# Products of a zero tile on TensorE in three waits of a fused transformer layer

### What does this kernel compute?

```python
def reference(x, ...):
    xn = layernorm(x)
    # attention
    q = (xn @ Wq + bq).reshape(B, S, H, Dh)
    latent = xn @ Wl + bl
    k = (latent @ Wk + bk).reshape(B, S, H, Dh)
    v = (latent @ Wv + bv).reshape(B, S, H, Dh)
    attn = softmax(einsum('bihd,bjhd->bhij', q, k) * SCALE)
    a = einsum('bhij,bjhd->bihd', attn, v).reshape(B, S, D) @ Wo + bo
    # feed-forward: 8 heads, two sub-keys of 32, the best 4 of each
    f = (xn @ fWq + fbq).reshape(B, S, 8, 32)
    f = batchnorm(f) * gamma + beta              # mean and variance over all tokens
    s0, s1 = l2norm(f[..., :16]) @ k0.T, l2norm(f[..., 16:]) @ k1.T
    top_s, idx = top16(all sums of the top 4 of s0 and of s1)
    w = softmax(top_s)
    y = einsum(up[idx], gelu(down[idx] @ xn) * w)
    return x + a + y
```

### What does the change do?

VectorE first sets 128 x 64 float32 of `onT`, a tile that isn't used until much later, to zero; read as bf16 it is a 128 x 128 zero tile. TensorE gets a function that multiplies this tile with itself, repeated to 512 columns, n times into a PSUM bank that holds nothing of use at that point. It is called with 10 at the start, with 5 ahead of the first `turn_x`, with 4 behind it, and with 4 ahead of the `sj` of each of slots 12, 13 and 14, where slot 12 first waits until VectorE has read `psO`. The results are never read.

```diff
+        zeros = onT[:, 0:P // 2].bitcast(BF16)
...
+            def keep_warm(n, bank):
+
+                for _ in range(n):
+                    mm(bank, zeros, zeros.unsqueeze(1).to_broadcast([P, 4, P]), start=True, stop=True)
+
+            pe.wait_ge(s["zeros"], 1)
+            keep_warm(10, psF[0])
             pe.wait_ge(s["w0"], NW0)
             mm(psW[0:L, 0:P], wl_sb[:, :], ident, start=True, stop=True).then_inc(s["wl"], 1)
             pe.wait_ge(s["wl_ev"], 1)
...
             last.then_inc(s["wkv"], 1)
+            keep_warm(5, psF[0])
             turn_x(0)
+            keep_warm(4, psF[0])
             pe.wait_ge(s["w"], NW)
             pe.wait_ge(s["wkv_ev"], 1)
...
                     last.then_inc(s["rnT"], 1)
+                if LAG + 1 <= slot <= LAG + 3:
+
+                    if slot == LAG + 1:
+                        pe.wait_ge(s["rn"], 1)
+                    keep_warm(4, psO)
                 n = slot - LAG
                 if n >= 0:
                     sj(n)
...
             step = [0]
+            V.memset(onT[:, 0:P // 2], 0.0).then_inc(s["zeros"], 1)
             V.memset(eps[:, :], LN_EPS).then_inc(s["eps"], 1)
```

More of the change, by code:

```diff
@@ L177, in program @@
         names = (
-            "w0 w w2 eps stats aggr std rstd nm xn xT xnT vzero vzero2 vone kone pad pad2 "
+            "w0 w w2 zeros eps stats aggr std rstd nm xn xT xnT vzero vzero2 vone kone pad pad2 "
             "wl wl_ev wkv wkv_ev q q_ev k k_ev v v_ev f f_ev f_st "
```

### What did one profiled run look like?

How to read it: one execution, slowest core, us unless ns; L and a number is a source line. 1 busy time by engine, 2 the same in 40 slices (tenths; PEclk the granted TensorE clock), 3 DMA queues, 4 the chain that set the end, 5 groups by cost and what they waited for, 6 DMA issues and landing times.

```text
span 348.3 us, 9625 instructions
## 1 busy us (share of the span) xinstructions
PE 311.8 (90%) x3024; PEld 168.1 (48%) x3024; DVE 320.7 (92%) x1393; ACT 265.2 (76%) x446; POOL 274.0 (79%) x527
## 2 busy tenths in 40 slices
PE   3898997976999999999999989999999999998886
PEld 2455554332445554545454545454544545555445
DVE  6599989989999999999999999999999999999681
ACT  3699995978687877787768686868677787878781
POOL 6288885835869898989898989888898989898930
PEclk9999999996999999999999999999999999999999
DMA  4765666217121112213030303030303030000001
GB/s 122 212 172 138 175 179 179 75 53 128 37 63 48 47 51 60 78 34 93 18 91 22 108 3 109 2 108 5 108 19 92 19 92 20 3 20 1 19 17 30
DMA packets 45886, 24.81 MB, mean 71 GB/s; under 512 B 5452, under 2 KB 45708, under 8 KB 45836
## 3 DMA queue, kind: packets, MB, share of 16 engines
q1 hardware_dynamic: 45836, 24.20, 25.9%
HBM read 15.54 MB, written 8.39 MB: 69 GB/s over the span
## 4 chain that ended last, share of the span: by engine, by line
PE 63%; ACT 17%; DVE 9%; issue 8%; POOL 1%; ACTq 0%; POOLq 0%; DVEq 0%
PE bank L690 13%; PE SJ L670 9%; PE bank L716 9%; PE bank L709 9%; PE SI L629 6%; ACT Eb L449 5%; PE bank L744 3%; ACT s_sb L410 3%; PE SJ L779 2%; ACT onT L432 2%; PE bank L745 2%; ACT fwq_in L456 2%; PE bank L736 2%; PE bank L646 1%; ACT fqT L328 1%
## 5 line engine op out<-in xcount | busy, mean ns | idle before, releaser
L1002 DVE TENSOR_REDUCE negm<-SI 128x4 f32<-128x1024 f32 x128 | 153.2, 1208 | 1.0 <-PE SI L629 1.0
L449 ACT ACTIVATE Eb<-SJ 128x1024 f32<-128x1024 f32 x117 | 119.2, 1019 | 10.3 <-PE SJ L670 10.2
L690 PE MATMUL bank<-Eb,vhat 128*18 128x256 f32 x1024 | 68.7, 386 | 0.9 <-ACT Osb L488 0.9
L670 PE MATMUL SJ<-QS,KS 50*128 50x256 bf16 x484 | 48.2, 278 | 10.3 <-ACT Eb L449 9.8
L1305 POOL TENSOR_TENSOR prod<-r_sb,a 128x1024 f32<-128x1024 f32 x28 | 53.5, 1910 | 0.0
L629 PE MATMUL SI<-KS,QS 48*128 48x256 bf16 x512 | 50.6, 277 | 1.8 <-DVE negm L1002 1.8
L1028 DVE MAX8 top<-s_sb 128x8 f32<-128x32 f32 x480 | 47.6, 177 | 2.9 <-ACT s_sb L410 0.8
L1052 DVE MATCH_REPLACE8 r_sb<-top,s_sb 128x36 f32<-128x36 f32 x240 | 40.5, 181 | 0.0
L690 PEld LDWEIGHTS bank<-Eb,vhat 128*18 128x18 f32 x1024 | 24.2, 98 | 26.8 <-issue 13.7
L629 PEld LDWEIGHTS SI<-KS,QS 48*128 48x128 bf16 x512 | 18.7, 95 | 35.2 <-issue 21.1
L716 PE MATMUL bank<-cst,prod 128*128 128x128 f32 x240 | 32.4, 278 | 3.3 <-ACT s_sb L410 3.3
(11 more groups left out here) (213 smaller groups left out, 622.5 us busy)
## 6 DMA issues: line engine op xcount, KB each, us to landing
qk_parts<-parts SPq DMA_DIRECT2D x48, 128.0 KB, 2.4
QS<-qk_parts SPq DMA_DIRECT2D x32, 96.0 KB
KS<-qk_parts SPq DMA_DIRECT2D x32, 96.0 KB
x_sb<-L_attn_x SPq DMA_DIRECT2D x8, 256.0 KB, 3.4
QS<-qk_parts SPq DMA_DIRECT2D x32, 64.0 KB
KS<-qk_parts SPq DMA_DIRECT2D x32, 64.0 KB
out<-ysb SPq DMA_DIRECT2D x16, 128.0 KB, 2.3
QS<-qk_parts SPq DMA_DIRECT2D x32, 32.0 KB
```

Source lines behind the costliest of these rows:

```text
L449: A(Eb[:, n % 4, :], SJ[:, :], ACT.Exp).then_inc(s["ex"], 1)
L670: last = mm(second(n)[:, (e * BT + t) * S:(e * BT + t + 1) * S], KS[r, b % RING, pr, t * P:(t + 1) * P], QS[r, b % RING, pr, :], start=Tru ...
L690: last = mm(psO[32 * c:32 * c + 2 * VC, (q % 2) * S:(q % 2 + 1) * S], vhat[:, v0:v0 + 2 * VC], Eb[:, (2 * g + c // 2) % 4, e0:e0 + S], sta ...
L1002: V.tensor_reduce(negm[:, bb % 2, :, :, pr].rearrange("p t e -> p e t"), SI[slot % 2][:, :].rearrange("p (e t j) -> p e t j", e=2, j=S), a ...
```

### How long did it take before?

| | |
|---|---|
| median of 3 runs | 353.02 us (352.87 to 353.14) |
| the profiled execution | 350.41 us, its span 348.3 us |
| busy over the span: TensorE, VectorE, ScalarE, GpSimd | 90%, 92%, 76%, 79% |
| chain that ended last, by engine | PE 63%, ACT 17%, DVE 9%, issue 8% |
| granted TensorE clock | mean 0.99; below 1.00 only between 80 and 90 us |

### What was predicted before the run?

The prediction took half-speed TensorE to bound the first chunk and a fully busy VectorE the slots. Start 1.3 plus slots 0.35 gave 1.65 us off 353.02, about 351.4 us, range 350.4 to 352.4.

### Faster or slower?

The edit saved 0.64% of the run time.

The changed kernel takes 350.87 us (median of 20 executions, 347.89 to 354.06) where the kernel before takes 352.84 us (median of 20 beside it, 350.58 to 353.55). The ratio is 0.9936, 95% interval 0.9911 to 0.9962: faster by 0.6%. On a second chip it took 349.24 us (12 executions) beside 352.41 us (19 executions), ratio 0.9919 (0.9883 to 0.9955). The ratios leave out executions more than 1.5% above the quickest of their kernel, here those near 354 us; with the three of them counted, the mean of the 20 is 1.7 us under the mean of the 20 before.

What follows compares the result with a forecast made beforehand.

Steps and rivals of the forecast that it cites:

- Step 1: First chunk: TensorE at full speed before the first turn; everything behind it 1.4 us sooner, less about 0.1 us for the memset.
- Step 2: Slots: VectorE is busy for all 2.00 us of a half-clock window, so full clock returns 0.16 us, perhaps 0.2 more.
- Step 3: Slots: four zero products of 512 columns take about 0.9 us and fit in the 1.02 us of an exponential.
- the rival: Slots: clock falls anyway, twelve zero products run at half speed, VectorE starves some 2.5 us; near 354.0 us; slower 0.06.
- The other rival: Slots: TensorE, not VectorE, paces them, so the 1.5 us it loses at half speed returns too; 350.1 us; no chance given.

### Why the forecast of a gain was right and its terms were not

The forecast was 351.4 us, 1.65 us off: 1.3 from the start, 0.35 from the slots. The measured median was 350.87 us, 2.0 off, and 3.2 off on a second chip. The direction held, and so did the mechanism at the start; the reading of the slots did not. That the sum came within 0.5 us on the first chip is in part luck: both terms were too small, and falls of the clock elsewhere, which the forecast left out, took back about as much.

**The main cause.** The gain is TensorE's clock, in two places of about equal worth. With the zero products at the start alone the kernel took 350.17 us, and with those of slots 12 to 14 alone 350.37 us, beside 352.40 us before: 2.2 and 2.0 us by the medians, 2.3 (1.5 to 3.2) and 1.4 us (0.5 to 2.4) by the ratios with their intervals. With the same products cut to one column each, and every wait and the memset kept, it took 353.23 us: no gain. The parts add up to 4.3 us by the medians, and the whole change reaches that only in its best executions (347.7 to 348.1 us, 11 of 32, clock 1.000). In the others the granted clock falls somewhere else. The profiles show this as a sum of two terms: the time to the first row maximum (the end of the first stage) and the rest of the span. The rows of the row maxima, with the start of the first and of the last, before, changed, with the products of the start alone and of the slots alone:

```profile
L1002 DVE TENSOR_REDUCE negm<-SI x128: 1160/1216/1227, 57.1 to 319.9; 128x4 f32<-128x1024 f32 x128
...
L1018 DVE TENSOR_REDUCE negm<-SI x128: 1161/1216/1228, 56.8 to 320.3; 128x4 f32<-128x1024 f32 x128
...
L1013 DVE TENSOR_REDUCE negm<-SI x128: 1161/1216/1227, 55.4 to 319.7; 128x4 f32<-128x1024 f32 x128
...
L1015 DVE TENSOR_REDUCE negm<-SI x128: 1157/1216/1227, 58.1 to 320.0; 128x4 f32<-128x1024 f32 x128
```

| profiled execution | to the first maximum, us | the rest, us | clock at half |
|---|---|---|---|
| before | 57.1 | 291.2 | 82 to 88 |
| one-column products | 58.4 | 292.7 | 84 to 94 |
| slots alone | 58.1 | 290.3 | nowhere |
| start alone | 55.4 | 292.7 | 81 to 92 |
| changed kernel | 56.8 | 291.9 | 8 to 12, near 60 |
| changed kernel, second chip | 56.8 | 291.7 | 8 to 11, near 60 |
| changed, and products in slots 1 and 2 | 57.0 | 290.3 | 7 to 11 |
| the same, second chip | 55.7 | 290.3 | nowhere |

(The rest is the span less the first column. Ahead of the first switch to full speed the clock column reads 1.00 whatever the durations say (in the kernel before, the first q projection took 2.04 us at 1.00 and a later one 1.12), and "nowhere" means behind that switch.) Without products at the start the first stage took 57.1 to 58.4 us, with them 55.4 to 55.7, or 56.8 to 57.0 where the clock fell again. The rest took 290.3 us at full clock, 291.2 to 292.7 with the stretch behind 81 us, and 291.7 to 291.9 with the one near 60.

**Step 1, full speed before the first turn, and the first chunk gains about 1.4 us, less 0.1 for the memset.** Right in mechanism, too small in size, and with two steps misread. The forecast took 0.86 us for a projection like q at full speed; that row was k's, and a later q projection takes 1.12 us, so q gains less than the 1.18 us counted. It also let the turn end 0.68 us sooner; the five zero products ahead of it moved its start from 8.50 to 8.67 us, and with the four transposes at 0.60 us instead of 1.12 it ended 0.35 us sooner. In the profile of the start alone q took 1.10 us, 0.94 less, from 10.15 us where 9.95 was forecast. ScalarE, whose normalising of the next chunk had moved up by 0.18 us, began on q 1.28 us sooner (1.05 forecast). The features came 1.79 us sooner, which TensorE's own rows account for: q started 0.34 us sooner, k another 0.90 and the features' projection another 0.54. The features, not q, pass the gain on: the first maximum came 1.8 us sooner. The memset delayed VectorE's first statistics by 0.06 us, where 0.1 was counted. Against the typical execution before the gain is probably more, since the switch to full speed can come later. The profiled one before had its k projection done in 1.56 us, while that of the slots alone, with the same start but for the memset, shows half speed up to the features (the first row is of the kernel before):

```profile
12.32 1.56 PE L544 MATMUL SJ<-xnT,wkv 128*128 128x512 f32 x2
...
12.38 1.91 PE L545 MATMUL SJ<-xnT,wkv 128*128 128x512 f32 x2
...
14.09 2.12 PE L553 MATMUL SI<-xnT,fwq_in 128*128 128x512 f32 x3
```

Its first stage took 1.0 us more. The products don't make full speed certain either: in three of the five profiles with them at the start the clock fell to half again for the windows at 7 to 12 us, and the first stage lost 1.1 to 1.6 of the gain. Behind the ten products TensorE has only one short product and a wait for ScalarE's copy of it. That wait was 0.63 and 0.90 us in the two profiles in which the clock held, and 0.98, 1.11 and 0.97 us in the three in which it fell, the last two with 0.15 and 0.55 us more of idle time ahead of the short product. So the clock fell where the idle time was longer, but no run varied the wait, and the cause of these falls is not shown.

**Step 2, the slots give back 0.35 us because VectorE is full there.** This is the step that failed: the slots' products alone gave 2.0 us. Two things were wrong in it. It was read from an untypical execution: the profiled one, at 350.41 us and a clock of 0.990, is like 12 of the 43 timed ones. The other 31 have a mean clock of 0.984 or 0.985, that of the two profiled executions whose stretch is longer (the start alone and the one-column products), so they probably have the longer stretch too; no execution of the kernel before with such a clock was profiled. At the end of that stretch TensorE is busy for all of 4.00 us, and VectorE, with one-column products, waits 0.92 us at once for the first scores and is busy for only 3.05 of 4.00 us, where at full clock it is busy for 4.00 of 4.00. And even for the shorter stretch the price was too low: the rest of the span is 291.2 us with it and 290.3 without, 0.9 us and not 0.35. VectorE looked busy while TensorE fell behind, and part of the delay was paid only later. The changed kernel's own fall near 60 us had put its row maxima 1.18 us behind those before at 79 us (79.34 against 78.16); they were 0.93 us behind at 90 us (90.47 against 89.54), where the stretch before has just ended, but 0.67 at 102 us (102.75 against 102.08), and the spans end 0.4 us apart.

The Trainium skill (TensorE: Matmul & The Clock Gate, Part 1: The HAM clock gate) says that half clock is the default, lifted by activity, and that the moment of the switch varies between runs of one kernel. This case agrees: with one-column products at the start q still took 2.05 us, and the same ten products took 4.32 us in one profile of the changed kernel and 3.98 in the other.

**Step 3, four zero products take about 0.9 us and fit in the wait for an exponential.** Right: in slots 12 to 14 the four took 1.04 us in the timeline, an exponential 1.02, and the next score product began 0.06 us after it. The rows of slot 12 in the changed kernel:

```profile
81.44 1.04 PE L579 MATMUL bank<-onT 128*128 128x512 bf16 x4 [0.43 <-DVE rn L1032]
...
81.55 1.02 ACT L450 ACTIVATE Eb<-SJ 128x1024 f32<-128x1024 f32 x1
...
82.63 0.39 PE L680 MATMUL SJ<-QS,KS 50*128 50x256 bf16 x4 [0.15 <-ACT Eb L450]
```

The clock was 1.00 from 66 us on in that profile, so the rival (the clock falls all the same, 354.0 us) didn't come true there; where it fell in the four executions near 354 us isn't visible. The other rival, in which the slots give back what TensorE loses, was nearer to the truth for this term, and its 350.1 us (1.3 and 1.5 us off 353.02 would be 350.2) nearer for the sum on the second chip.

**What the sum left out.** A fall of the clock near 60 us, worth 1.4 to 1.6 us, is in both profiles of the changed kernel. There VectorE's first row maxima hold TensorE up twice, for 1.02 and 0.74 us, with 0.39 us of score products between. These waits are the same in the profile before, where the clock didn't fall. Two rows of the changed kernel, then the second of them before:

```profile
58.08 0.39 PE L639 MATMUL SI<-KS,QS 48*128 48x256 bf16 x4 [1.02 <-DVE negm L1018]
59.21 0.39 PE L639 MATMUL SI<-KS,QS 48*128 48x256 bf16 x4 [0.74 <-DVE negm L1018]
...
59.53 0.39 PE L629 MATMUL SI<-KS,QS 48*128 48x256 bf16 x4 [0.74 <-DVE negm L1002]
```

Eight more zero products in them kept the clock up there in two profiles of two, and left 1 of 12 executions above 350 us instead of 16 of 32; the medians, though, were 348.20 in one comparison and 349.17 beside the changed kernel's 349.24 in the other. Why the changed kernel has a mean clock of 1.000 in only 11 of 32 executions and the kernel with the slots' products alone in 10 of 12 stays open, as does how often the kernel before has it, since an execution that isn't profiled shows only its mean clock.

### What carries over to other kernels?

Filling waits of TensorE with products that nobody reads is worth what the clock costs in the stage that follows, and here it worked by their columns, not by their number; look for all such waits, since a fall that is prevented in one place leaves those in others. An engine that is busy in all of a stretch doesn't prove that a slower neighbour is free there: ask how far the neighbour falls behind, and what is paid when the stretch goes on. Before pricing a dip of the clock from one profile, see where that execution lies among the timed ones; here it was among the quickest third.

### What was not expected of the hardware?

- The half-speed stretches differ between executions of the same program: the changed kernel has a mean granted clock of 1.000 in 11 of 32 and of 0.981 to 0.995 in the others. The times of the changed kernel come in groups 1.4 to 1.6 us apart, from 347.7 to 354.1 us, which is wider than the 350.4 to 353.6 us of the kernel before.
- A continuous series of ten 512-column products from 0.97 us to 5.3 or 5.0 us did not protect the clock for long: it fell at 8 us in both profiles of the changed kernel, with the turn of the first chunk then at 1.06 us instead of 0.60. The Trainium skill (TensorE: Matmul & The Clock Gate, HAM oscillation — how this bites in real kernels) tells of a kernel whose clock falls again at each DMA wait of some 3 to 5 us between bursts. The rows agree that the clock falls behind gaps, but here the waits were shorter: 0.98 us ahead of the wkv product, among small products, and 1.02 and 0.74 us near 60 us.
